# An audio tower on one core: the gate products of the experts' mixtures on four column tiles

**Profile.** The page is one execution under the profiler, slowest core; times in us unless marked ns, Lnnn a source line. Parts: engine busy times, 40 slices in busy tenths (PEclk is TensorE's granted clock), DMA queues, the critical chain, the costliest instruction groups (busy, mean ns, idle before and its releaser), DMA issues.

```text
span 984.0 us, 39626 instructions
## 1 busy us (share of the span) xinstructions
PE 903.5 (92%) x16320; PEld 604.0 (61%) x16320; DVE 815.4 (83%) x1916; ACT 732.6 (74%) x2759; POOL 719.0 (73%) x1055
## 2 busy tenths in 40 slices
PE   4798999999999999999999999999999999989841
PEld 3365666666666666666666666666666666656630
DVE  3545687889898888989899888989899888889877
ACT  1566878878888888878878888878888888885520
POOL 2333245577888787888888787878889788879893
PEclk9778999999999999999999999999999999999975
DMA  6301111110111011111111011111100000000000
GB/s 199 105 7 35 42 42 41 41 42 10 45 45 36 15 43 45 45 45 45 45 45 42 11 43 44 44 46 45 45 14 14 7 13 11 14 13 15 17 8 17
DMA packets 40931, 36.48 MB, mean 37 GB/s; under 512 B 27312, under 2 KB 30512, under 8 KB 40752
## 3 DMA queue, kind: packets, MB, share of 16 engines
q1 hardware_dynamic: 40406, 33.91, 12.3%
q10 hardware_dynamic: 250, 0.05, 0.0%
q0 software_dynamic: 96, 0.00, 0.0%
HBM read 25.08 MB, written 3.08 MB: 29 GB/s over the span
## 4 chain that ended last, share of the span: by engine, by line
PE 75%; ACT 16%; DVE 6%; issue 1%; DMA 1%; POOL 1%; POOLq 0%; DVEq 0%
ACT pu L1123 14%; PE psum L782 10%; PE psum L808 9%; PE psum L703 7%; PE psum L731 6%; PE psum L693 5%; PE psum L685 5%; PE psum L767 5%; PE psum L610 4%; PE psum L635 3%; PE psum L711 3%; PE psum L801 2%; PE psum L821 2%; PE psum L797 2%; PE psum L817 2%; PE psum L621 2%
## 5 line engine op out<-in xcount | busy, mean ns | idle before, releaser
L1123 ACT ACTIVATE pu<-psum,mx 128x94 f32<-128x94 f32 x768 | 248.2, 370 | 8.0 <-DVE mx L1404 6.7
L1123 ACT ACTIVATION_READ_ACCUMULATOR pu<-psum,mx 128x1 f32 x768 | 182.2, 238 | 0.0
L474 POOL TENSOR_TENSOR pu<-pu,pr 128x752 f32<-128x752 f32 x96 | 138.6, 1446 | 34.3 <-DVE pr L1408 34.2
L1404 DVE TENSOR_REDUCE mx<-psum 128x8 f32<-128x752 f32 x96 | 90.1, 939 | 87.3 <-PE psum L693 83.1
L1166 ACT ACTIVATE pT<-psum 96x512 f32<-96x512 f32 (+1 forms) x224 | 131.1, 601 | 34.1 <-PE psum L782 29.9
L508 POOL TENSOR_TENSOR st<-st,neg_half 128x12 f32<-128x12 f32 x64 | 146.0, 2281 | 5.0
L782 PE MATMUL psum<-ident_w,pu 128*96 128x128 f32 (+1 forms) x896 | 132.1, 277 | 13.2 <-ACT pu L1123 7.4
L1433 DVE TENSOR_REDUCE mx<-psum 128x16 f32<-128x1536 f32 (+2 forms) x96 | 116.5, 1213 | 11.2 <-PE psum L767 11.2
L782 PEld LDWEIGHTS psum<-ident_w,pu 128*96 128x96 f32 (+1 forms) x896 | 99.5, 135 | 39.8 <-issue 17.2
L1436 DVE TENSOR_TENSOR pu<-psum,mx 128x1536 f32<-128x1536 f32 (+2 forms) x96 | 117.5, 1224 | 3.3
L808 PE MATMUL psum<-gx,ct 128*128 128x84 f32 x768 | 101.9, 276 | 0.0
(11 more groups left out here) (187 smaller groups left out, 2203.2 us busy)
## 6 DMA issues: line engine op xcount, KB each, us to landing
xs<-in_x SPq DMA_DIRECT2D x64, 375.0 KB, 3.7
vb<-va SPq DMA_DIRECT2D x32, 128.0 KB, 2.2
out_h<-ho SPq DMA_DIRECT2D x126, 16.0 KB, 1.4
out_h<-ho SPq DMA_DIRECT2D x126, 7.5 KB, 1.4
vc<-va SPq DMA_DIRECT2D x96, 16.0 KB, 2.2
gx<-in_L_ffn_gate_w SPq DMA_DIRECT2D x16, 0.2 KB
fc<-in_L_ffn_fc_w SPq DMA_DIRECT2D x12, 1.0 KB
fc<-in_L_ffn_fc_b SPq DMA_DIRECT2D x12, 0.1 KB
```

What stands on the lines that cost most here:

```text
L474: pool.tensor_tensor(p, p, bcast(pr[:, j, :, :].rearrange("p a b -> p (a b)"), 2, NTOK), ALU.mult).then_inc(at_normed, 1)
L1123: ins = act.activation(pu[:, j, par, hp, 0:NTOK], psum[:, (low, high)[par], NTOK * hp:NTOK * hp + NTOK], ACT.Exp, bias=mx[:, j, par, hp:hp ...
```

**Old kernel.**

| | us |
|---|---|
| median of 3 runs | 988.88 (986.07 to 990.84) |
| the profiled execution, its own time | 985.96 |
| its span | 984.0 |
| PE (TensorE) busy | 903.5 (92%), 16320 matmuls |
| PEld (weight loads) busy | 604.0 (61%) |
| DVE (VectorE) busy | 815.4 (83%) |
| ACT (ScalarE) busy | 732.6 (74%) |
| POOL (GpSimd) busy | 719.0 (73%) |
| PE's share of the chain that ended last | 75% |
| L808 (`turn_c`): its share of that chain | 9% |
| L808 matmuls, x768 | 101.9 busy |
| L808 weight loads, x768 | 93.9 busy |

**Task.**

```python
sx = jnp.einsum('bsh,ndh->bnsd', x, hl_w) + hl_b[None, :, None, :]
pad = sx == 0
...
qkv = jnp.einsum('bnest,bntd->bnesd', att, v)
qkv = jnp.where(pad[:, :, None], 0.0, qkv)
out = jnp.transpose(qkv, (0, 1, 3, 2, 4)).reshape(b, nh, s, ne * d)
gs = jax.nn.softmax(jnp.einsum('bnsf,nef->bnse', out, gate_w) + gate_b[None, :, None, :], axis=-1)
mixed = jnp.einsum('bnsed,bnse->bnsd', out.reshape(b, nh, s, ne, d), gs)
```

**Patch.** Each product of `turn_c` is split into four, one for each 32 columns of the stationary operand. Each part writes the 32 partitions of the same bank that belong to its columns, and reads all 84 moving columns. Results, waits and semaphores stay as they are.

```diff
             def turn_c(i, bank):
 
                 for e in range(NE):
-                    mm = pe.matmul(psum[:, bank, GC * e:GC * e + GC], ct3[:, i, 2 * (e % 2) + e // 2 if i == 1 else e, :], gx[:, e, :], start=True, stop=True)
+                    mixed = ct3[:, i, 2 * (e % 2) + e // 2 if i == 1 else e, :]
+                    for b in range(4):
+                        rows = slice(QB * b, QB * b + QB)
+                        mm = pe.matmul(psum[rows, bank, GC * e:GC * e + GC], mixed[:, rows], gx[:, e, :], start=True, stop=True)
                 mm.then_inc(c_turned, 1)
```

**Outcome.** About level: a run takes 0.3% less time than it did.

| | before | after |
|---|---|---|
| median | 986.45 us (14 runs, 984.93 to 990.84) | 983.56 us (14 runs, 982.24 to 986.72) |
| the profiled execution, its span | 984.0 us | 984.0 us |
| TensorE busy | 903.5 us | 899.4 us |
| weight loads busy | 604.0 us | 575.8 us |
| matmul records | 16320 | 18624 |

The ratio of the times is 0.997, with an interval of 0.9958 to 0.9982: the kernel became faster by 0.2 to 0.4%. The forecast was 1000 us in a range of 984 to 1014 us. The executions of a kernel are spread over 4 to 6 us.

The account below looks back on a forecast made before the run. TensorE was taken to bound the kernel where the change acts. Tiling changes cost 0.75 us a turn, shorter groups save 0.39 us: 0.36 us a turn, 11.5 us over 32 turns, giving 1000 us, range 984 to 1014 us.

Parts of the forecast that it names:

- the length of a wave of four tiled products: Split gate products of L808: a wave costs 70 ns if the tiles' loads run side by side; group taken as 0.73 us.
- two bounds for a group of eight waves: Split gate products: 0.56 us a group if the tiles' loads run side by side, 0.86 us if one after another.
- a saving of 0.13 us a group: Three gate product groups of L808: each goes from 0.86 to 0.73 us, 3 x 0.13 = 0.39 us a turn.
- the five changes of the tiling: Around the three gate groups: two added changes each for two groups, one for the third, 5 x 0.15 = 0.75 us a turn.
- loads side by side and 980 us: Gate groups save 0.30 us each, 0.15 us a turn net; with cheaper changes 980 us; faster by over 0.5%: chance 0.13.
- The middle value: Split gate group taken as 0.73 us, citing L801, whose eight waves of 64 moving columns need 0.79 us.
- The loads of L693: 16 loads within 0.18 us, taken to suggest that loads of different column tiles run side by side.
- the load bounds the group at full width: Unsplit gate products of L808: one every 107 ns, 84 moving columns need about 70 ns, the rest is loading 128 stationary columns.
- the price of a change of the tiling: TensorE between full and tiled products: 0.15 us a change, from L610 at 0.44 against 0.59 us and from L793.
- its sum: Whole loop: 0.75 us less 0.39 us adds 0.36 us a turn, 11.5 us over 32 turns, all on the chain.

**Why the prediction was wrong.**

**What decided the outcome.** The kernel became faster because the group of gate products that stands behind the tiled attention scores got shorter by 0.32 us, from 1.05 to 0.73 us, while the transposes behind it got longer by only 0.13 us, from 0.44 to 0.57 us. These 0.19 us a turn are the whole gain. The other two groups, between full-width products, save 0.14 us each and lengthen what follows them by 0.13 to 0.15 us. With the group behind the scores alone split (into two tiles of 64 columns) the ratio to the kernel before was 0.9953 (0.9937 to 0.9969), and two turns of the loop took 54.83 us in place of 55.08. With only the other two groups split, two turns took 55.09 us.

**The step that failed: the length of a wave of four tiled products.** A wave is what four column tiles do at once. The forecast had two bounds for a group of eight waves, 0.56 us if the four weight loads of a wave run side by side and 0.86 us if they go one after another, and settled on 0.73 us between them. The measured waves fill 0.72 - 0.15 = 0.57 us, which is the lower bound. That the group as a whole takes 0.72 to 0.73 us is no hit: this length has the change of the tiling at its start in it, which the forecast charged on top. With 42 moving columns in place of 84 on four tiles the group fell from 0.72 to 0.44 us, that is by 35 ns a wave: a wave is as long as its moving columns, at 0.83 ns a column, and the loads cost nothing on top. The term was sized at a saving of 0.13 us a group and was 0.29 us. Three groups save 0.87 us a turn in place of 0.39, against 0.71 us measured for the five changes of the tiling (forecast 0.75), and so the sign of the sum turned. The last 0.03 us of the measured 0.19 come from the entry behind the scores, which costs 0.16 us in place of 0.19. The forecast had named this case itself, loads side by side and 980 us, but gave a gain of over 0.5% a chance of 0.13 only.

The middle value came from another line, the mixing products of L801, whose eight waves of 64 moving columns take 0.79 us, more than their streaming. About 0.15 us of this is again the change of the tiling at its start, since it stands behind full-width transposes; the forecast did not take it off, and 80 ns a wave are left against 53 ns of streaming. That line has 64 small matmul records over eight tiles of 64 rows and 32 columns, where a group of gate products has 32 of 128 rows over four. Which limit holds it was not tried; it was not a measure for the gate products. The loads of L693, 16 within 0.18 us, were the better sign and were in the forecast. They lie closer than loads one after another would: at the full-width rate of 107 ns for 128 columns, 16 loads of 32 columns would take 0.43 us.

The Trainium skill, in "TensorEngine Tiling (Array Packing)", section Key Properties, says that different tiles can load weights and multiply in parallel. This case's trace agrees: the 32 weight loads of a split group, whose records are 110 ns long each, lie within 0.59 us. The Trainium skill, in "TensorE: Matmul & The Clock Gate", Part 3, says that a load overlaps with running matmuls only where the row group differs, though the same part also lets it go ahead for a background weight buffer. Here all four tiles share the same 128 rows, and a wave lasts 70 ns with 84 moving columns and 35 ns with 42, which is the streaming alone. The four loads of a wave have as many columns as the one load of 128 that holds a product for 107 ns, so one after another they would not fit. The measurement decides against the first of the two sentences as a rule for column tiles.

**What was right: the load bounds the group at full width.** The forecast read this from a product every 107 ns where 84 moving columns pass in 70 ns. With the moving columns halved and 128 stationary columns kept, a group took 0.82 us in place of 0.86. The loads set its length, and splitting the columns over tiles takes them out of the way. The Trainium skill, in "TensorE: Matmul & The Clock Gate", section LDWEIGHTS, says that a load takes P / 1.2 ns for P columns, an estimate of 107 ns for 128 columns; the trace agrees with 0.86 / 8 = 107 ns.

**What was right: the price of a change of the tiling.** The forecast took 0.15 us for each, from L610, which takes 0.44 us behind full-width products and 0.59 us behind tiled ones. Measured behind the new groups: transposes from 0.44 to 0.57 us twice, and those of `fx` from 0.22 to 0.37 us. The fixed part of a tiled group is 0.16 us, worked out from its lengths with 84 and with 42 moving columns. The Trainium skill, in "TensorEngine Tiling (Array Packing)", section Key Properties, says that a change of the tiling mode drains TensorE; the trace agrees, as each change costs 0.13 to 0.16 us here. The forecast counted the changes rightly as well: two for a group between full-width products, one more for the group behind the scores, which had paid for its entry before (1.05 us in place of 0.86). This is why the first two come out at zero (0.29 us saved, 0.28 to 0.30 us paid) and the third does not.

**What the forecast left out: not every saved microsecond reaches the end.** It carried its sum straight to the end, 32 turns at full value. TensorE saves 0.19 us in every turn, but the turns got shorter by 0.17 and 0.07 us in turn. The long turns are bounded by VectorE at 27.77 us: with four tiles and half of the moving columns left out in all three groups they stayed at 27.77 us, while the short ones went down to 26.65. TensorE gives the time back as a wait for VectorE's subtraction of the score maxima (L1436 before, L1439 after), ahead of the mask products (L762). In one long turn, before and then after:

```profile
559.98 1.23 DVE L1436 TENSOR_TENSOR pu<-psum,mx 128x1024 f32<-128x1024 f32 x1
561.34 0.10 PEld L762 LDWEIGHTS psum<-causB,causA 32*128 32x128 bf16 x4 [0.18 <-DVE pu L1436]
```

```profile
560.39 1.23 DVE L1439 TENSOR_TENSOR pu<-psum,mx 128x1024 f32<-128x1024 f32 x1
561.67 0.10 PEld L762 LDWEIGHTS psum<-causB,causA 32*128 32x128 bf16 x4 [0.29 <-DVE pu L1439]
```

Before, the mask products started 0.13 us after the subtraction had ended; now they follow it by 0.05 us, and TensorE's gain cannot go further there. In the whole kernel the weight loads of L762 waited for the subtraction 28 times and 7.5 us before, and 41 times and 10.9 us after.

**The sum once more.** About fifteen pairs of turns at 0.24 us give 3.6 us. With the group behind the scores alone on two tiles the whole gain arrives: its medians are 4.2 us apart, and its turns from the third to the last take 788.1 us in place of 792.1. The 2.9 us of the kernel after lie below that, and its trace shows a loss that was not there before. In four turns TensorE stops in the middle of the group behind the scores, for 0.07 to 0.41 us, waiting for nothing that the profile shows. The longest of them:

```profile
723.61 0.55 PE psum L811 x18
724.16 0.41 issue
724.57 0.49 PE psum L811 x14
```

The first three of these turns were longer than their kind by 0.32, 0.38 and 0.60 us, the fourth by about 0.5 us beside the same turn of the kernels with two tiles. A fifth turn was longer by 0.29 us without a stop: its scores just ahead of the split group took 0.96 us in place of 0.65. That makes 2.1 us. The kernel before has no such stop, nor have the kernels that leave the group behind the scores at 128 columns. Of the other kernels with 84 moving columns that split it, that with four tiles in this group alone had five stops, that with two tiles in all groups had two, and that with two tiles in this group alone had none.

The traces point at the supply of instructions. With four tiles in this group alone, the split group was stopped or stretched in 8 of 28 turns, by 2.7 us in all. These are the eight turns in which a packet of the instruction queue moved 1.5 to 2.0 us ahead of the group; in none of the other twenty did one move there. With two tiles in this group alone a packet moved there in three turns, and the group kept its 0.73 us: 16 records did not run short where 32 did. In the two kernels with all three groups split the match is looser: of the four stops of the kernel after two had such a packet and two had it 1.0 to 1.5 us ahead, and four turns with such a packet, one in the kernel after and three with two tiles, were undisturbed. The packets of that queue went from 129 in the kernel before to 147. No run took the fetching apart, so that TensorE runs out of instructions there, where the mask products, the scores and the split products follow each other (4, 32 and 32 records in 1.6 us), fits all this but is not shown. It fits that the group alone measured 0.9983 (0.9967 to 1.0) with four tiles and 0.9953 (0.9937 to 0.9969) with two, at the same length of the undisturbed turns: in the two traces the turns from the third to the last take 790.3 and 788.1 us.

**What to carry to other kernels.**

A float32 product bound by its weight load (here 128 stationary and 84 moving columns) got as short as its streaming when the stationary columns were spread over column tiles. Two tiles of 64 columns did at least as well as four of 32 (0.9955 against 0.997 of the time before), with half of the instructions. Count the changes of the tiling first, since each costs about 0.15 us in this kernel: a short group of eight matmul records just paid for a change in and out, and gained only where it stood beside a tiled group already. Where the sum is a small difference of two terms, each of which is uncertain by as much as the sum, the evidence for each is worth more than a middle value, and the engine that waits just behind the first, here VectorE, decides how much of the gain reaches the end.

**What was not expected of the hardware.**

Four weight loads on column tiles that share all 128 rows cost a wave nothing, down to waves of 35 ns, while one load of 128 columns holds a product for 107 ns. The width of the pieces made no difference between 64 and 32 columns (0.73 us a group with either). The clock granted to TensorE in the fill of the pipeline differed between two executions, 1.00 and 0.79 from 95 to 105 us. By the end of the fill the second of them lay 1.9 us behind, 0.9 us of it from the turn that ends there, which is more than half of what the change is worth.
